# Later turns of z in the samples' bank, a later residual, and a new order of the attention stage

## The diff under test

z is turned 10 ticks behind the gather and no longer 8, at the head of TensorE's tick, and into the free fourth quarter of the samples' bank and no longer into the taps' bank. The waits follow: the samples' turn now waits for the evictions of the z tiles turned in earlier ticks, the taps wait for the mix that read their bank, and the turn of z waits for the samples' evictions so far. The residual runs 3 ticks behind the projection and no longer 1. The attention stage starts 10 ticks ahead and no longer 8, the expansion at tick 58 and no longer 60, and the expansion's depthwise steps have two ticks fewer to lie in; the attention stage's steps and VectorE's table of costs get new positions and numbers.

```diff
--- before.py
+++ after.py
@@ -129,17 +129,17 @@
 
 
 N_TH = 3 * NT
-DVE_LAG = 1
+DVE_LAG, SUM_LAG = 1, 3
 
 
 LAG_DVE, LAG_PE = 1, 3
-LAG_TAPS, LAG_MIX, LAG_TURN = 6, 7, 8
+LAG_TAPS, LAG_MIX, LAG_TURN = 6, 7, 10
 TICKS = N_TH
 TAPS1 = TAPS - 1
 
 
-AHEAD = 8
-START = 60
+AHEAD = 10
+START = 58
 MIDDLE = 28
 
 
@@ -159,15 +159,16 @@
     for tick, name in ((10, "squares"), (12, "root0"), (13, "energy0"), (14, "pooled"), (16, "resize"), (17, "along_h"), (18, "along_w"),
                        (19, "conv3"), (20, "squeeze"), (20, "logits"), (21, "excite"), (21, "spatial")):
         put(name, 1, tick)
-    put("scale", 7, 22, 1.2)
-    put("rows1", 8, 28, 1.4)
-    put("cols1", 9, 33, 1.4)
-    put("corners", GT, 29, 2.4)
-    put("root1", 1, 40)
+    put("scale", 7, 24, 1.4)
+    put("rows1", 8, 29, 1.4)
+    put("cols1", 9, 34, 1.4)
+    put("corners", GT, 30, 1.65)
+    put("root1", 1, 41)
     put("energy1", 1, 42)
-    put("resize1", 1, 43)
-    put("conv", NT, 45, 1.05)
-    put("rows_and_weights", 4, 69)
+    put("resize1", 1, 44)
+    put("conv", NT, 46, 0.97)
+    for j, tick in enumerate((71, 72, 73, 73)):
+        out.append((tick, "rows_and_weights", j))
     return sorted(out, key=lambda x: x[0])
 
 
@@ -211,11 +212,11 @@
 
 
 
-    other = [1.8] * TICKS
+    other = [2.05] * TICKS
     for t, name, _ in ATTEND:
-        other[(t - AHEAD + DVE_LAG) % TICKS] += {"rows_and_weights": 2.5, "corners": 0.4, "scale": 1.5, "cols0": 0.25, "cols1": 0.25, "pooled": 3.0}.get(name, 0)
+        other[(t - AHEAD + DVE_LAG) % TICKS] += {"rows_and_weights": 2.6, "corners": 0.55, "scale": 0.7, "cols0": 0.36, "cols1": 0.36, "pooled": 4.0, "logits": 0.7}.get(name, 0)
     weight = [1.0] * (N_U * TAPS1)
-    first, end = 2, TICKS - 6
+    first, end = 2, TICKS - 8
     steps, products = [], []
     span = [(START + age) % TICKS for age in range(first, end)]
     level = (sum(weight) + sum(other[t] for t in span)) / len(span)
@@ -241,7 +242,7 @@
 
 
 DW_TICK, PRODUCTS = expand_schedule()
-assert PRODUCTS[-1][0] + DVE_LAG < TICKS and ATTEND[-1][0] + DVE_LAG < TICKS
+assert PRODUCTS[-1][0] + SUM_LAG < TICKS and ATTEND[-1][0] + DVE_LAG < TICKS
 N_DW = len(DW_TICK)
 
 CLEARS = [U_OF[TILES[len(TILES) - 4 + b - HB]] + 1 for b in range(HB)]
@@ -812,6 +813,9 @@
                 pe.wait_ge(s_mul, sa.at(N_TH, n + 1))
 
                 wait(pe, s_stev, sa.at(N_TH, n))
+
+                t = -(-(n + LAG_PE - LAG_TURN) // 3)
+                wait(pe, s_zev, sa.at(NT, t))
                 bank = s_bank
                 k = sa.slot(N_TH, n, RING)
                 for a in range(THIRD):
@@ -820,27 +824,31 @@
 
             def taps(sa, t):
                 wait(pe, s_stev, sa.at(N_TH, 3 * t + 3))
-                wait(pe, s_zev, sa.at(NT, t))
+                wait(pe, s_z, sa.at(NT, t))
                 k = sa.slot(NT, t, 2)
                 for tap in range(TAPS):
                     mm = pe.matmul(y_bank[:, 0:C], samp[:, k, tap, :], wd[:, tap, :], start=(tap == 0), stop=(tap == TAPS - 1))
                 mm.then_inc(s_yd, 1)
 
-            def turn_z(sa, t):
+            def turn_z(sa, t, follow):
                 pe.wait_ge(s_z, sa.at(NT, t + 1))
-                pe.transpose(y_bank[0:C, P:2 * P], zt[:, sa.slot(NT, t, 2), :], ident[:, :]).then_inc(s_ztr, 1)
+
+                turned_before = 3 * t + LAG_TURN - LAG_PE
+                wait(pe, s_stev, sa.at(N_TH, turned_before if follow else min(turned_before, N_TH)))
+                wait(pe, s_zev, sa.at(NT, t))
+                pe.transpose(s_bank[0:C, 3 * P:4 * P], zt[:, sa.slot(NT, t, 2), :], ident[:, :]).then_inc(s_ztr, 1)
 
             def iteration(new, old, at, sa, last):
                 for tick in range(TICKS):
+                    im, n = sampling(tick, LAG_TURN, sa, last)
+                    if im is not None and n % 3 == 0:
+                        turn_z(im, n // 3, sa is not None)
                     im, n = sampling(tick, LAG_PE, sa, last)
                     if im is not None:
                         turn_samples(im, n)
                     im, n = sampling(tick, LAG_TAPS, sa, last)
                     if im is not None and n % 3 == 0:
                         taps(im, n // 3)
-                    im, n = sampling(tick, LAG_TURN, sa, last)
-                    if im is not None and n % 3 == 0:
-                        turn_z(im, n // 3)
                     ex, age = expanding(tick, new, old)
                     if ex is not None:
                         for st, name, u, c in PRODUCTS:
@@ -1054,7 +1062,7 @@
 
                     wait(act, s_zst[k], sa.use(NZ, q, 2) * 16)
                     wait(act, s_bn, sa.at(N_BN, BN_AT[q - 1]) if q else sa.at(N_BN, 0))
-                act.activation(zc[:, k, a * P:(a + 1) * P], y_bank[0:C, P:2 * P], ACT.Copy).then_inc(s_zev, 1)
+                act.activation(zc[:, k, a * P:(a + 1) * P], s_bank[0:C, 3 * P:4 * P], ACT.Copy).then_inc(s_zev, 1)
 
             def iteration(new, old, at, sa, last):
                 for tick in range(TICKS):
@@ -1344,7 +1352,7 @@
                         statistics(im, n // 3 // 4)
                     if ex is not None:
                         for st, name, u, c in PRODUCTS:
-                            if st + DVE_LAG == age and name == "project":
+                            if st + SUM_LAG == age and name == "project":
                                 residual(ex, u, c)
                     im, age = attending(tick - DVE_LAG, at, old)
                     if im is not None:
```

## The computation

```python
# per image x (96, 56, 56); 32 images
h   = relu(bn(conv1x1(x, w1)))               # 96 -> 576 channels
h   = relu(bn(depthwise3x3(h, wdw)))
x   = x + bn(conv1x1(h, w2))                 # 576 -> 96
mag = abs(rfft2(x)); fe = mag.mean(channels)
ca  = sigmoid(cp2 @ relu(cp1 @ pooled(conv(mag))))             # channel attention
s   = concat(mean(x), sqrt(mean(x * x)), resize(fe))
sa  = sigmoid(conv1x1(relu(conv3x3(conv15(s)))))               # spatial attention
y   = x * ca * sa
aux = concat(y, coordinates, resize(abs(rfft2(y)).mean(channels)))
offset, gate = conv3x3(aux), sigmoid(conv1x1(relu(conv3x3(aux))))
sampled = bilinear_samples(y, 9 taps at pixel + offset)        # 4 corners each
z   = (1 - gate) * conv3x3(y) + gate * einsum(sampled, def_w)
out = relu(batchnorm_over_the_whole_batch(z) + x)
```

## Where the time went without the edit

| quantity | value |
|---|---|
| time, median of 3 runs | 12418.48 us (12406.26 to 12425.34) |
| profiled execution | 12418.93 us, span 12416.8 us |
| TensorE matmul busy | 10033.4 us (81%) |
| VectorE busy | 10395.7 us (84%) |
| GpSimd busy | 8003.4 us (64%) |
| ScalarE busy | 5401.4 us (44%) |
| DMA mean rate | 151 GB/s |
| chain that ended last | PE 43%, DVE 29%, issue 13%, DMA 7%, ACT 5%, POOL 2% |

### One profiled run, no edit

The page is one execution under the profiler, slowest core; times in us unless marked ns, Lnnn a source line. Parts: engine busy times, 40 slices in busy tenths (PEclk is TensorE's granted clock), DMA queues, the critical chain, the costliest instruction groups (busy, mean ns, idle before and its releaser), DMA issues.

```text
span 12416.8 us, 203677 instructions
## 1 busy us (share of the span) xinstructions
PE 10033.4 (81%) x60102; PEld 7927.5 (64%) x60102; DVE 10395.7 (84%) x23311; ACT 5401.4 (44%) x10441; POOL 8003.4 (64%) x7204
## 2 busy tenths in 40 slices
PE   5888888888888888888888888888888888888740
PEld 2576666667666666766666676666677666667630
DVE  7788988988898898889889888988988898897642
ACT  3444444444444444444444444444444444444212
POOL 0166676766777676666767666666766677676750
PEclk7788878888887888888787988878888888888755
DMA  0255555555555555555555555555555555555569
GB/s 20 60 152 155 152 154 150 150 146 153 155 153 154 149 149 146 150 155 151 156 149 148 146 154 154 150 153 147 150 147 152 153 151 155 147 146 157 172 191 293
DMA packets 642169, 1869.67 MB, mean 151 GB/s; under 512 B 148071, under 2 KB 258159, under 8 KB 622582
## 3 DMA queue, kind: packets, MB, share of 16 engines
q0 software_dynamic: 460800, 1416.04, 40.4%
q1 hardware_dynamic: 180220, 439.85, 11.5%
HBM read 1573.36 MB, written 280.77 MB: 149 GB/s over the span
## 4 chain that ended last, share of the span: by engine, by line
PE 43%; DVE 29%; issue 13%; DMA 7%; ACT 5%; POOL 2%; SPq 1%; DVEq 0%; ACTq 0%; POOLq 0%
PE bank L806 17%; DVE gbuf L1296 13%; DVE sums L1164 8%; PE bank L826 7%; PE bank L664 6%; PE bank L818 3%; DMA xb<-x_scratch 2%; PE bank L694 2%; DMA abuf<-sa_scratch 2%; PE bank L653 2%; POOL gbuf L616 2%; PE bank L796 1%; PE bank L651 1%; PE bank L686 1%; PE bank L713 1%
## 5 line engine op out<-in xcount | busy, mean ns | idle before, releaser
L616 POOL DMA_INDIRECT gbuf<-corner_scratch,rowi x7200 | 8003.2, 1112 | 4000.1 <-issue 1979.4
L1296 DVE SCALAR_TENSOR_TENSOR gbuf<-gbuf,wts 128x192 f32<-128x192 f32 (+1 forms) x14400 | 4415.4, 361 | 294.6 <-DMA gbuf<-corner_scratch,rowi 245.0
L1164 DVE SCALAR_TENSOR_TENSOR sums<-hbuf,wdw,sums 128x784 f32<-128x784 f32 x3072 | 3171.7, 1032 | 24.6
L826 PE MATMUL bank<-wd,samp 97*128 97x96 f32 x14400 | 2206.1, 321 | 0.6 <-ACT zc L1057 0.6
L806 PE MATMUL bank<-wc,aux 102*128 102x164 f32 x14400 | 2190.1, 308 | 5.8 <-DMA aux<-freq_scratch 5.8
L806 PEld LDWEIGHTS bank<-wc,aux 102*128 102x128 f32 x14400 | 2089.7, 194 | 144.0 <-issue 77.2
L826 PEld LDWEIGHTS bank<-wd,samp 97*128 97x128 f32 x14400 | 2158.8, 238 | 15.9 <-issue 12.6
L1046 ACT ACTIVATE samp<-bank 96x384 f32<-96x384 f32 x2400 | 1162.8, 484 | 1792.5 <-PE bank L818 1780.1
L818 PE MATMUL bank<-ident,gbuf 128*96 128x128 f32 x7200 | 1476.8, 323 | 264.5 <-ACT samp L1046 134.3
L818 PEld LDWEIGHTS bank<-ident,gbuf 128*96 128x96 f32 x7200 | 964.4, 149 | 723.9 <-issue 485.5
L892 ACT ACTIVATE hbuf<-bank,scb 128x448 f32<-128x448 f32 (+1 forms) x1024 | 729.8, 713 | 992.4 <-PE bank L653 574.6
(11 more groups left out here) (149 smaller groups left out, 10701.2 us busy)
## 6 DMA issues: line engine op xcount, KB each, us to landing
corner_scratch<-cort SPq DMA_DIRECT2D x416, 384.0 KB
gbuf<-corner_scratch,rowi POOLq DMA_INDIRECT x7200
gbuf<-z_scratch SPq DMA_DIRECT2D x32, 1200.0 KB, 12.8
xb<-in_x SPq DMA_DIRECT2D x32, 1176.0 KB, 7.7
x_scratch<-xb SPq DMA_DIRECT2D x32, 1176.0 KB, 5.9
abuf<-sa_scratch SPq DMA_DIRECT2D x32, 1176.0 KB
xb<-x_scratch SPq DMA_DIRECT2D x32, 1176.0 KB, 16.4
out<-dwo SPq DMA_DIRECT2D x32, 1176.0 KB, 8.1
```

Source lines behind the costliest of these rows:

```text
L616: pool.indirect_dma_start(out=gbuf[:, k, 4 * a:4 * a + 4, :].rearrange("p a c -> p (a c)"), out_offset=None, in_=corner_d[sa.par], in_offs ...
L826: mm = pe.matmul(y_bank[:, 0:C], samp[:, k, tap, :], wd[:, tap, :], start=(tap == 0), stop=(tap == TAPS - 1))
L1164: dve.scalar_tensor_tensor(out=ends if tap == TAPS1 - 1 else acc, in0=hb[:, dy:dy + QUART, dx:dx + W], scalar=wdw[:, k, tap + 1:tap + 2], ...
L1296: ins = dve.scalar_tensor_tensor(out=to, in0=step, scalar=wts[:, sa.par, t, THIRD * th + a, axis:axis + 1], in1=to, op0=ALU.mult, op1=ALU.add)
```

## Timing with the edit

Run time went down by 2.3%.

The changed kernel takes 12133.17 us (median of 4 runs, 12119.06 to 12140.27), against 12412.37 us for the kernel before in the same runs. The ratio is 0.9774, 95% interval 0.976 to 0.9788, so 279 us less. That is inside the forecast range, but 148 us above the forecast time.

What follows compares the result with a forecast made beforehand. VectorE and TensorE were taken to share the limit, each waiting for the other. Gains of 335 us less 111 gave 224 for 414 of 800 z tiles, 433 overall: about 11,985 us, between 11,690 and 12,340.

Steps and rivals of the forecast that it cites:

- neither is saturated: Steady part, 6,000 us: VectorE busy 5,284 and idle 716, TensorE busy 5,102 and idle 898, each holding up the other.
- All of the residual's 218.0 us: VectorE's wait at the residual behind ScalarE's eviction of the projection, claimed to go entirely: 218.0 us of 6,000.
- Half of the mix's wait (77): VectorE's wait at the mix behind the taps, 154.8 us of 6,000, claimed to fall by 77.
- Half of the map's wait, 40 us: VectorE's wait at the scale behind the broadcast attention map, 79.3 us of 6,000, claimed to fall by 40.
- up to 111 us for the shared bank: Cost on TensorE: samples' turn waits for z's eviction, 414 of 269 ns, 111 us of 6,000 if all exposed.
- VectorE can only gain if TensorE, with its 442.9 us of waiting, can follow: TensorE's turn of z waits 442.9 us of 6,000 for the mix; turning z later should nearly end that.
- The strongest way to the other side: Lags only move waits, new attention order exposes ScalarE chains, shared bank adds 215 us: 12,633 us; slower had chance 0.11.
- 433: Forecast gain in us over the whole run: net 224 for 414 tiles of z, scaled to 800.

## Review

### Why the prediction was right in direction and too large in size

The main cause of the 279 us (12412 to 12133) is the new order, that is the new ticks of the attention stage and of the expansion's steps beside it; with the old order back, and the two new lags (of z's turn and of the residual) kept, the kernel took 12377 us. What the new order does is to take VectorE's waits out of the stretch from the scale to the convolutions, where VectorE sets the pace: 105.7 us an image before, 92.7 after. There VectorE waited 7.0 us for the corners, 4.3 for the squares of the transform and 4.0 for the residual behind ScalarE's eviction of a projection; now it waits 2.4, 0.2 and 0. The strongest single thing among those that were moved alone is where one piece of TensorE's work stands, the projection of the second quarter of the rows. Before, it lay among the corners of the second transform (ticks 24 and 25, corners at 21 to 31), and VectorE waited for corners behind it. Now it lies ahead of them (ticks 18 and 19, corners from 20), in the time that TensorE would spend waiting for the scale. With only the end of the depthwise steps put back, which also moves that projection among the corners, the kernel took 12270 us. With that projection alone moved two ticks later and all else as changed, it took 12509 us, and that stretch went from 92.7 to 104.0 us an image while every other stayed within 0.5 us. So the projection's place is enough to undo the gain. That it alone makes the gain is not shown: no run moved it ahead of the corners in the old order. How the old order's 244 us divide between it, the slower corners (77 us by the median with the old rate put back) and the other steps is not settled: in the kernel before, 41.2 of 118.3 us of the wait for corners came within 9 us after an eviction of a projection, the rest elsewhere, and the parts don't simply add up.

Point by point:

- "So neither is saturated: the loss is that each waits for the other within one tick." This was read from averages, and it is where the sum went astray. Cut by the work of the attention stage, TensorE is busy 113.6 of 114.5 us an image in the convolutions, and elsewhere VectorE is the fuller engine (113.5 of 121.0 us in the transforms and maps, 89.2 of 105.7 from the scale to the convolutions). The Trainium skill, page "Perfetto Trace Analysis", section "Optimization Strategy", says that a kernel can have several regimes with a different most-contended engine in each, and that gaps are to be looked for within the regime. The trace agrees, with these numbers.
- "All of the residual's 218.0 us." This term was worth nothing. With the residual alone put back to one tick the kernel took 12136 us, against 12133; its wait returned (216.3 us of 6,000), and the mix's wait fell from 277.6 to 89.2 us. Most of that wait lies in the convolutions (9.2 us an image before), where VectorE waits for TensorE whatever it waits at. The 4.0 us an image that lay between the scale and the convolutions didn't shorten that stretch either as long as the old order stood: with the old order put back and the residual left late, it took 105.7 us as before, and the corners, the squares and the gathers waited longer.
- "Half of the mix's wait (77)." Wrong in sign: it grew from 154.8 to 277.6 us of 6,000, since it took over the residual's idle time.
- Half of the map's wait, 40 us. The wait itself went (79.3 to 0 us), but the stretch that it ended, transforms and maps, did not get shorter: 121.0 us an image before, 122.6 after, with 5.5 us more of VectorE's work in it.
- Against it, up to 111 us for the shared bank. Nothing. With z in a bank that nothing else uses the kernel took 12139 us. The new wait for z's eviction, 219.2 us of 6,000, lies for 10.7 us an image in the short stretch of rows and weights, in which VectorE waits only 0.7 of 19.4 us; in the bank of its own the same wait stood behind the samples.
- "VectorE can only gain if TensorE, with its 442.9 us of waiting, can follow." Right in part, and smaller than it looked. With z alone put back, 295.9 us of that wait came back and the kernel took 12226 us, 93 us more: two thirds of the gain stayed without it.
- The strongest way to the other side, that the new order would expose chains through ScalarE, had the sign wrong where it counts. From the scale to the convolutions the order took those chains away: VectorE's waits there fell from 15.9 to 2.9 us an image, 13.0 us, which is the whole of that stretch's gain. The sum had no term for it. New waits for ScalarE did come up (77.2 us of 6,000 for the depthwise steps' first tap), but they lie in the convolutions (4.5 us an image), where TensorE is full.
- Part was given back where TensorE is full: the convolutions' stretch went from 114.5 to 120.8 us an image. The records show some 27 more matmuls in it (768 against 741), since the convolutions are spread over two more ticks and the sampling stage's matmuls fall among them (162 of its tap matmuls an image against 144). TensorE's busy time there grew by 4.1 us, its idle time by 2.2. With the old order the stretch has its old length and 742 matmuls. No run moved the convolutions alone.

So the direction held, and 279 us stand against 433 because the two largest terms that the sum gives the change, the residual's wait and the shared bank, were worth nothing, while the term that made most of the gain was missing. That the time still fell inside the range is luck more than working.

### What to carry to other kernels

Before waits are added up, cut the time by the engine that is full: idle time of VectorE in a stretch that TensorE fills is only renamed when its wait is removed (of 216 us of the residual's wait 188 came back as the mix's, at no change in time). In a program of fixed order, ask of each long piece what its engine would wait for at that place: 8 us of matmuls put where TensorE would wait for the scale hold nothing up, and two ticks later they cost 375 us over the run. A constant that spaces one kind of work may move another: two ticks at the depthwise end moved a projection among the corners too, and the kernel got 137 us slower.

### What the runs showed of the hardware

After TensorE had stood still for 10.51 us, its granted clock was 0.50, that is 1.2 GHz, in the next 3.5 us, and the work took longer: three transposes of samples 0.84 us, where the same took 0.49 us at 1.00 (2.4 GHz). Busy times by stretch of the changed kernel before, in and after the stop (length; PE, PEld, DVE, ACT, POOL; clock, DMA share, GB/s), and then two of its turns of samples (L822), before and after the stop:

```profile
5050.00:5063.40 13.40, 13.08 (x98) 11.76 (x97) 10.98 (x24) 6.74 (x17) 10.24 (x11) 1.00 0.55 160
5063.40:5075.20 11.80, 1.29 (x8) 0.60 (x6) 11.03 (x25) 2.00 (x5) 9.47 (x8) 0.74 0.41 120
5075.20:5078.70 3.50, 3.48 (x13) 2.32 (x14) 3.46 (x5) 2.08 (x4) 3.20 (x2) 0.50 0.18 56
```

```profile
5053.23 0.49 PE L822 MATMUL bank<-ident,gbuf 128*96 128x128 f32 x3
...
5075.20 0.84 PE L822 MATMUL bank<-ident,gbuf 128*96 128x128 f32 x3 [10.51 <-ACT zc L1065]
```

The Trainium skill, page "TensorE: Matmul & The Clock Gate", section "HAM oscillation — how this bites in real kernels", says that waits of TensorE can throttle it, so that the work after them starts slow. The trace agrees, from 1.00 to 0.50. I had not expected that it would show so little here: VectorE was busy through the stop (11.03 of 11.80 us) and behind it (3.46 of 3.50 us). That it cost nothing is read from that; no run has the changed kernel without the stop.
